# A stack of cross-attention layers: the values step moved directly behind the scores step in four slots of the narrow stage

**Profile.** How to read it: one execution, slowest core, us unless ns; L and a number is a source line. 1 busy time by engine, 2 the same in 40 slices (tenths; PEclk the granted TensorE clock), 3 DMA queues, 4 the chain that set the end, 5 groups by cost and what they waited for, 6 DMA issues and landing times.

```text
span 392.0 us, 8397 instructions; the slowest of 8 cores (388.9 to 392.0 us)
## 1 busy us (share of the span) xinstructions
PE 373.0 (95%) x3232; PEld 332.2 (85%) x3232; DVE 238.2 (61%) x498; ACT 241.9 (62%) x459; POOL 123.2 (31%) x149
## 2 busy tenths in 40 slices
PE   6989998998999998899999999999999999999997
PEld 4888797887899875688999899899879999989997
DVE  7578677667784687644556244374737565576742
ACT  4677844657677867536856536657347665486763
POOL 2264735372224405117514144414403111111020
PEclk9999999999999999999999999999999999999999
DMA  7448243121131532101154020433000212011101
GB/s 190 134 109 245 95 133 109 28 81 55 39 117 55 170 134 82 54 2 33 52 187 161 28 82 2 160 110 110 1 2 7 85 58 71 2 56 56 54 2 54
DMA packets 10391, 31.37 MB, mean 80 GB/s; under 512 B 1328, under 2 KB 4208, under 8 KB 10352
## 3 DMA queue, kind: packets, MB, share of 16 engines
q1 hardware_dynamic: 10352, 30.83, 25.1%
HBM read 29.26 MB, written 0.52 MB: 76 GB/s over the span
## 4 chain that ended last, share of the span: by engine, by line
PE 62%; issue 18%; ACT 5%; DVE 5%; POOL 5%; DMA 4%; SPq 0%; POOLq 0%; ACTq 0%
PE bank L524 33%; PE bank L943 7%; PE bank L780 6%; PE bank L925 4%; DMA kv_raw<-in_kv 4%; PE bank L903 2%; POOL probs_wide L1893 2%; PE bank L499 2%; PE bank L680 2%; PE bank L915 1%; ACT q_block L1124 1%; PE bank L660 1%; PE bank L836 1%; POOL rstd L1822 1%; DVE row_max L1645 1%
## 5 line engine op out<-in xcount | busy, mean ns | idle before, releaser
L1893 POOL TENSOR_TENSOR probs_wide<-exp_wide,inv_sum 128x256 f32<-128x256 f32 x32 | 19.6, 613 | 114.0 <-DVE inv_sum L1704 114.0
L1846 POOL TENSOR_TENSOR kv_lo<-kv_raw,kv_hi 128x512 fp32r<-128x512 f32 x21 | 29.5, 1426 | 36.7 <-ACT kv_hi L1064 34.5
L1406 DVE TENSOR_TENSOR chain_lo<-chain_raw,chain_hi 128x1024 fp32r<-128x1024 f32 x26 | 32.9, 1273 | 12.9 <-ACT chain_hi L1058 12.9
L524 PE MATMUL bank<-xT_hi,chain_hi 128*128 128x256 f32 (+1 forms) x148 | 39.5, 348 | 0.9 <-ACT xT_hi L1099 0.7
L524 PE MATMUL bank<-xT_lo,chain_hi 128*128 128x256 f32 (+1 forms) x148 | 36.7, 329 | 0.1
L524 PE MATMUL bank<-xT_hi,chain_lo 128*128 128x256 f32 (+1 forms) x148 | 36.4, 327 | 0.0
L1284 ACT ACTIVATE q_wide<-bank,columns 128x512 f32<-128x512 f32 x32 | 22.0, 688 | 21.9 <-PE bank L524 20.6
L1290 ACT ACTIVATE exp_wide<-exp_wide 128x260 f32<-128x260 f32 x32 | 13.3, 415 | 31.1 <-DVE exp_wide L1695 31.1
L524 PE MATMUL bank<-kv_hi,cT_hi 128*128 128x256 f32 x128 | 27.6, 297 | 2.4 <-ACT early_store L1080 2.4
L943 PE MATMUL bank<-chain_hi,head_hi 128*128 128x256 f32 x104 | 29.7, 285 | 0.0
L1710 DVE SCALAR_TENSOR_TENSOR head_lo<-bank,columns,head_hi 128x512 fp32r<-128x512 f32 x26 | 19.5, 751 | 16.4 <-ACT head_hi L1309 16.4
(11 more groups left out here) (200 smaller groups left out, 1051.7 us busy)
## 6 DMA issues: line engine op xcount, KB each, us to landing
chain_raw<-in_chain SPq DMA_DIRECT2D x26, 512.0 KB, 3.8
kv_raw<-in_kv SPq DMA_DIRECT2D x10, 768.0 KB, 5.0
contexts<-in_kv SPq DMA_DIRECT2D x5, 768.0 KB, 5.5
chain_raw<-in_chain SPq DMA_DIRECT2D x4, 256.0 KB, 7.7
v_there<-v_here SPq DMA_DIRECT2D x8, 128.0 KB, 2.3
rows<-in_rows SPq DMA_DIRECT2D x1, 640.0 KB, 9.1
contexts<-in_ctx SPq DMA_DIRECT2D x2, 256.0 KB, 3.3
x<-in_x SPq DMA_DIRECT2D x1, 512.0 KB, 7.4
```

What stands on the lines that cost most here:

```text
L524: mm = pe.matmul(to, stationary(left, k), moving(right, k), start=(n == 0 and k == 0), stop=(n == len(parts) - 1 and k == depth - 1))
L1406: nc.vector.tensor_tensor(chain_lo[:, at, :], chain_raw[:, b % CHAIN_RAW, :], chain_hi[:, at, :].bitcast(F32), ALU.subtract).then_inc(chai ...
L1846: nc.gpsimd.tensor_tensor(kv_lo[:, at, part], raw_of(u)[:, part], kv_hi[:, at, part].bitcast(F32), ALU.subtract).then_inc(kv_low, 1)
L1893: nc.gpsimd.tensor_tensor(probs_wide[:, h % 2, :, :], exp_wide[:, h % 2, :, 0:SEQ], inv, ALU.mult).then_inc(w_normed, 1)
```

**Old kernel.**

| | before |
|---|---|
| median of 3 runs | 392.72 us |
| the profiled execution's own time | 393.73 us |
| its span, slowest core | 392.0 us |
| span of the 8 cores | 388.9 to 392.0 us |
| TensorE busy | 373.0 us, 95% |
| ScalarE, VectorE, GpSimd busy | 241.9, 238.2, 123.2 us |
| granted TensorE clock | 1.0 (0.996 on two cores) |
| TensorE in the chain that ended last | 62%, and 18% issue |

**Task.**

```python
def reference(x, ctx, ...):
    x = L0(x, ctx)   # x + tanh(gate) * attention(x, layer_norm(ctx)), 16 heads of 16
    x = L1(x, ctx)   # x + attention(layer_norm(x), ctx), 16 heads of 16; then an MLP of 1024 with tanh gelu
    x = L2(x, ctx)   # channel attention over instance-normalised x and ctx
    x = L3(x, ctx)   # two attentions, 16 heads of 128 with a learned key and value each; then an MLP of 1024
    return x

# the attention of L0 and L1
scores = jnp.einsum('bhtd,bhsd->bhts', Q, K) * scale      # "scores"
scores = jnp.where(mask, scores, low)
attn = jax.nn.softmax(scores, axis=-1)
out = jnp.einsum('bhts,bhsd->bhtd', attn, V)              # "values"
```

**Change tried.** In slots 4 and 6 of layer 0, and slots 4 and 6 behind the start of layer 1 (slots 15 and 17), which have both scores and values, `narrow_attend` is issued directly behind `narrow_score`. Before, it stood behind the turn and, in slots 6, 15 and 17, behind a piece as well. In the other slots the order stays, and no instruction is added or taken away.

```diff
--- before.py
+++ after.py
@@ -695,6 +695,7 @@
 
             def narrow():
 
+                with_scores = range(4, UNITS, 2)
                 for slot in range(NARROW_SLOTS):
                     if slot == L1_START:
                         fill("narrow", slot)
@@ -703,6 +704,8 @@
                     for g, start in enumerate(NARROW_START):
                         if slot and slot - start in range(0, UNITS, 2):
                             narrow_score(g, (slot - start) // 2)
+                            if slot - start in with_scores:
+                                narrow_attend(g, slot - start - 3)
                     if slot == 13:
                         turn_normal("x1", 1, x_norm)
                     behind_scores, behind_turn = PIECE_POINTS.get(slot, (0, 0))
@@ -717,7 +720,7 @@
                             fill("narrow", slot, pieces=slice(behind_scores, behind_turn))
                         if slot == start + 8 and g == 0:
                             narrow_project(g, 0)
-                        if 0 <= slot - start - 3 < UNITS:
+                        if 0 <= slot - start - 3 < UNITS and slot - start not in with_scores:
                             narrow_attend(g, slot - start - 3)
                         if slot == start + 7:
                             narrow_turn_heads(g, 0)
```

**After the run.** Change in run time: +0.17%.

The changed kernel takes 393.21 us, the median of 19 runs (392.62 to 393.88), beside 392.64 us for the kernel before in as many. The ratio is 1.0017, with a 95% interval of 1.0010 to 1.0024: slower by 0.17%, which is about 0.67 us with an interval of 0.4 to 0.9 us. The forecast was 393.2 us. One of the 19 executions of the kernel before fell in a slower state of the chip (436.57 us), and the ratio leaves it out.

What follows compares the result with a forecast made beforehand. The prediction took TensorE to bound the stage, busy for 95% of the span. Slots 4, 15 and 17 counted about 0, slots 6 and 7 +0.6 us, partly absorbed to about +0.5 us: 393.2 us, range 392.2 to 394.3.

Steps and rivals of the forecast that it cites:

- TensorE bounds the stage, and only waits filled or opened count: Whole narrow stage: TensorE is busy 95% of the span, so moved unchanged work counts only by waits it fills or opens.
- Slot 4 is worth nothing: Slot 4: the copy the values read was done before the scores ended and nothing idled there, so 0.
- In slot 6 the values wait about 0.4 us for the copy: Slot 6: scores end near 39.85, ScalarE's copy of the turned probabilities at 40.21, so the values wait about 0.4 us.
- The turn of slot 7 waits for the exponential behind the later copy: +0.6 us: Slot 7: copy and exponential come about 0.7 us later, so the turn starts near 44.4 instead of 43.77, +0.6 us.
- Slot 15 gains 0.28 us and gives it back: Slot 15: values fill the 0.28 us wait before the piece; the 0.69 us eviction before the next takes it back, about 0.
- Slot 17 is worth nothing: Slot 17: the copy the values read was done before the scores ended and nothing idled there, so 0.
- The strongest way to the other side: Slots 6, 7, 15: ScalarE's copies move forward, values fill both waits (0.26 + 0.28 us), slot 7 does not slip: 392.2 us.

**Why the prediction was right, and where its steps were not.**

The terms: TensorE makes the scores, the turn transposes the probabilities, ScalarE copies the turn out and takes the exponential for the next one, and the values read the copy. A piece is a projection for a later layer that fills TensorE's time in between.

The main cause first. The change makes the kernel 0.17% slower (393.21 us against 392.64, ratio 1.0017, 1.0010 to 1.0024) through slots 6 and 7: from the scores of slot 6 to the head transposes of slot 7 TensorE takes 6.56 us instead of 5.76, +0.80 us, and this has two halves.

- **The values no longer stand behind the turn of slot 6 (0.40 us).** The turn of slot 7 needs ScalarE's copy of the turn before and then an exponential. From turn to turn this took 1.80 us before and after on a usual core. The values of 0.59 us used to fill that time; now they stand ahead of it and push it back, and TensorE waits 0.67 us in it. The turn of slot 7 comes 0.60 us later by this, and 0.20 of it is no loss, since the head transposes behind had waited that long for VectorE's division. With only slot 6 changed the stretch took 6.16 us, and with the values between the piece and the turn, where no wait for the copy is left, the same 0.67 us stood there.
- **Slot 4 and slot 6 together (another 0.40 us).** With the values of slot 4 ahead of its turn, the turn ends 0.6 us later, and so does ScalarE's row behind it: copy, exponential, bias blocks, key blocks, next copy. The values of slot 6 read this next copy and now come directly behind the scores, so they wait 0.33 us. With slots 4 and 6 changed the stretch took 6.54 us, with slot 6 alone 6.16, with slots 4, 15 and 17 but not 6 it took 5.76. With the changed order kept and ScalarE's bias blocks moved a slot earlier the wait was gone, and the stretch back at 6.16 us.

Beside this stand -0.18 us in slot 4 and +0.09 in slots 15 and 16; together +0.71 us, and the ratio gives 0.67.

Point by point:

- *TensorE bounds the stage, and only waits filled or opened count.* Right in the main: its work is the same, and nearly all of the loss is waits. Not in full: slot 4 became 0.18 us shorter without a wait filled, by the changed order alone. Between slot 7 and slot 15 nothing is absorbed (16.52 and 18.19 us, before and after).
- *Slot 4 is worth nothing.* Wrong, twice. By itself it saves 0.18 us. And it is what delays ScalarE for slot 6. The step looked only for idle time at slot 4's own place, and not at what the later turn releases.
- *In slot 6 the values wait about 0.4 us for the copy.* The size was right (0.33 us of waiting, 0.40 from start to start), the reason not. It was read from a copy that started 0.86 us behind the scores, on the slowest core of that execution, where ScalarE had waited 2.12 us for weights. On four of the eight cores the copy started 0.07 or 0.08 us behind them, which leaves it done when the scores are, and with slot 6 alone changed seven cores had no such wait. On these it took the delay from slot 4.
- *The turn of slot 7 waits for the exponential behind the later copy: +0.6 us.* The mechanism was right and decides the result: 0.67 us of waiting. The term was mis-sized. Most cores lost 0.80 us in the stretch, while the core whose rows were used lost 0.31. The step's own terms (0.4 us, the values, 1.7 us for the piece) put the turn at 42.55, 0.76 us later, and from that made +0.6. Two of them are too long: the piece takes 1.49 us from its start to the next start where nothing waits, not 1.7, and the values 0.59, not 0.66, since the last matmul of a group ran on while the next group started (on a usual core the piece's ended at 39.10 us by the profile, and the turn behind it began at 38.94). On most cores the turn of slot 7 slipped by 1.00 us behind the scores (4.38 to 5.38 us), and only 0.20 us of it met slack at the head transposes.
- *Slot 15 gains 0.28 us and gives it back.* Right in the mechanism: the next piece waits 0.35 us for VectorE's eviction, and slots 15 and 16 take 0.09 us more.
- *Slot 17 is worth nothing.* Right in sum: 4.84 us before and after. The turn of slot 18 comes 0.09 us earlier behind the scores, and the head transposes wait for VectorE's division as before.
- *The strongest way to the other side, no slip in slot 7 and 392.2 us.* It did not come. Even with ScalarE's copy in time, slot 7 waited 0.67 us.

The mechanism that decides the result, the turn of slot 7 held by ScalarE's later copy and exponential, was forecast. That the forecast of 393.2 us met 393.21 so closely is luck: an omitted gain (-0.18 us) stood against a term that was 0.2 us too small, the wait for the copy was read from a core where it had another cause, and the kernel before measured 392.64 us here and not 392.72.

**What to carry to other kernels.**

A step of TensorE that stands behind a step that others must answer (here the turn, answered by ScalarE's copy and exponential) covers their time, though nothing is idle beside it; moving it in front gives the whole chain a later start. Ask of every moved step what it was covering, and what the step it passed releases on the other engines, also a slot or two further on. Changes in single slots need not add up when they meet in the row of one engine, here ScalarE's: -0.18 us (slot 4) and +0.40 (slot 6) became +0.60 together. And read such distances on several cores: the slowest core of one execution can be the one whose weights came late, and it shows waits that the others don't have.

**What the runs showed of the hardware that was not expected.**

The order of the steps costs time beside their work, and it goes with the matmul form. In slot 4, from the start of the turn (form 128\*128) to the start of a piece of the same form is 0.41 us, to the start of the values (128\*64) 0.59 us; from the values to a piece or a turn it is 0.59 or 0.60 us. Scores (a third form, 64\*128), turn, values, piece changes form three times; scores, values, turn, piece twice, and scores to values takes 1.09 or 1.10 us, just as scores to turn does. That is the 0.18 us of slot 4 (0.17 to 0.22 on the eight cores), without any wait there in either timeline of core 0. One change fewer is not always worth as much: in slot 17 the piece is followed by the turn after 1.48 us where the values followed it after 1.57, 0.09 us. That the form is the cause, and not something else in which these steps differ, no run separates. The Trainium skill, "TensorEngine Tiling (Array Packing)", section "Key Properties", says that changing the tiling mode drains TensorE; this trace agrees in so far as the order with one change fewer was shorter, by 0.18 us in slot 4.

The rest of the spread between cores goes with the arrival of the weights: in the kernel before, ScalarE waited 2.12, 1.82 and 1.64 us for them on cores 3, 5 and 7, and these had 6.26, 6.09 and 5.92 us in the stretch; the other five, where it waited at most 1.57 us, had 5.75 or 5.76. With the piece of slot 6 behind the turn the cores spread from 6.09 to 7.05 us. So the spread depends on the order as well.
